# Five instead of four tiles of each chunk looked up by TensorE in the second layer of a graph network

### What does this kernel compute?

```python
x = x + _L0_gnn_ref(h, edge_index, ...)
h = jnp.maximum(_layernorm(x, axis=-1), 0.0)
x = x + _L1_gnn_ref(h, src, dst, edge_weight)
...
def _L1_gnn_ref(x, edge_src, edge_dst, edge_vals):
    B, K, C, D, E, H = (0.1, 5.0, 1.0, 5.0, 0.9, 0.1)
    f = B + x * (1.0 - x / K) * (x / C - 1.0)
    xi = x[edge_src]
    xj = x[edge_dst]
    msg = edge_vals[:, None] * xi * xj / (D + E_ * xi + H * xj)
    return f + jax.ops.segment_sum(msg, edge_src, num_segments=n)
```

### What was edited?

`PT[1]`, the number of tiles looked up in each chunk of the second layer, goes from 4 to 5, so GpSimd gathers 11. The fifth tile is a second unit: its product goes to columns 256 to 511 of the PSUM bank that also takes the folded rows (`p_folded[s]`), and its masked product to further space of `prod`. The columns of the lookup have one buffer for both parities, and the digits of the odd chunks lie in an unused end of `stat_m`. The semaphore counts follow: the ring of masked units is 4, both units of a chunk are waited for together, and `pick` also waits until the folded rows in its bank were copied.

```diff
--- before.py
+++ after.py
@@ -42,10 +42,10 @@
 
 STEPS = TILES // DC
 assert STEPS % DU == 1
-PT = {1: 4, 2: 12, 3: 3}
+PT = {1: 5, 2: 12, 3: 3}
 UNITS = {n: [(o, min(4, PT[n] - o)) for o in range(0, PT[n], 4)] for n in PT}
 UN = {n: len(UNITS[n]) for n in PT}
-RING = {1: 2, 2: 3, 3: 1}
+RING = {1: 4, 2: 3, 3: 1}
 DT = TILES // 8
 SG = 2
 SHARED = CT // OG - SG
@@ -343,9 +343,9 @@
         prod16 = prod[:, :, :, :].rearrange("p t a c -> p (t a c)").bitcast(F16)
         hid16 = hid[:, :, :].rearrange("p j e -> p (j e)").bitcast(F16)
         packed16 = packed[:, :, :, :, :].rearrange("p s t d c -> p (s t d c)").bitcast(F16)
-        oht = {1: part_of(hid16, 0, (2, B, PT[1] * EP))} | {
+        oht = {1: part_of(hid16, 0, (B, PT[1] * EP)).unsqueeze(1).to_broadcast((NP, 2, B, PT[1] * EP))} | {
             n: part_of(dig_p.bitcast(F16), 0, (2, B, PT[n] * EP)) for n in (2, 3)}
-        lob = {1: part_of(packed16, 0, (2, 2, PT[1] * EP))} | {
+        lob = {1: [part_of(t, at, (2, PT[1] * EP)) for t, at in ((packed16, 0), (dig_p.bitcast(F16), 2 * 2 * BT * R0))]} | {
             n: part_of(dig_g.bitcast(F16), 0, (2, 2, PT[n] * EP)) for n in (2, 3)}
         masked3 = (prod[:, :, :, :].rearrange("p t a c -> p (t a c)")[0:NP, 0:2 * PT[3] * EP]
                    .rearrange("p (r e) -> p r e", r=2))
@@ -364,11 +364,22 @@
         def unit_masked(n, u, s):
 
             o, tiles = UNITS[n][u]
-            slot = u if n == 2 else s
-            return part_of(prod16, slot * 8 * EP, (2, tiles * EP))
+            if n == 1:
+                return part_of(prod16, s * 8 * EP if u == 0 else (2 * 8 + s * 2) * EP, (2, tiles * EP))
+            return part_of(prod16, u * 8 * EP, (2, tiles * EP))
+
+        def digits_of(n, s):
+            return lob[1][s] if n == 1 else lob[n][:, s]
 
         def unit_picked(n, u, s):
+            if n == 1 and u == 1:
+                return p_folded[s][0:NP, 2 * EP:4 * EP].rearrange("p (q w) -> p q w", q=2)
             return picked[n][u if n == 2 else s][0:NP, :, 0:UNITS[n][u][1] * EP]
+
+        def units_done(n, u):
+
+
+            return UN[n] if n == 1 else u + 1
 
 
         zb = dig_p.bitcast(F32)[:, 0:2 * BT * R0].rearrange("p (b t f) -> p b t f", b=2, f=R0)
@@ -483,7 +494,7 @@
 
                             sp.wait_ge(s_masked[n], (2 * i + s) * UN[n] + (RING[n] - UN[n]))
                         at = bass.ds((i * (2 * CT) + (s * CT + CT - PT[n])) * EP, PT[n] * EP)
-                        sp.dma_start(lob[n][:, s], digits_t.rearrange("d t e -> d (t e)")[:, at].unsqueeze(0)
+                        sp.dma_start(digits_of(n, s), digits_t.rearrange("d t e -> d (t e)")[:, at].unsqueeze(0)
                                      .to_broadcast((NP, 2, PT[n] * EP))).then_inc(s_lob[n][s], 16)
 
                 def load_low2(i, s, first=False):
@@ -1342,9 +1353,9 @@
                     if blocks[0] == 0:
                         dve.wait_ge(s_lob[n][s], (i + 1) * 16)
 
-                        dve.wait_ge(s_picked[n], (chunk + 1) * UN[n])
+                        dve.wait_ge(s_picked[n], (chunk + (2 if n == 1 else 1)) * UN[n])
                     for b in blocks:
-                        last = v.tensor_scalar(oht[n][:, s, b, :], lob[n][:, s, 0, :], row_lo[:, b:b + 1], None,
+                        last = v.tensor_scalar(oht[n][:, s, b, :], digits_of(n, s)[:, 0, :], row_lo[:, b:b + 1], None,
                                                ALU.is_equal)
                     if blocks[-1] == B - 1:
                         last.then_inc(s_oht[n], 1)
@@ -1352,11 +1363,11 @@
                 def keep_high(n, s, chunk, u):
 
                     o, tiles = UNITS[n][u]
-                    dve.wait_ge(s_picked[n], chunk * UN[n] + (2 * UN[n] + u + 1))
-
-                    dve.wait_ge(s_folded[n], chunk * UN[n] + (u + 1))
+                    dve.wait_ge(s_picked[n], chunk * UN[n] + (2 * UN[n] + units_done(n, u)))
+
+                    dve.wait_ge(s_folded[n], chunk * UN[n] + units_done(n, u))
                     v.scalar_tensor_tensor(unit_masked(n, u, s),
-                                           lob[n][:, s, 1, o * EP:(o + tiles) * EP].unsqueeze(1)
+                                           digits_of(n, s)[:, 1, o * EP:(o + tiles) * EP].unsqueeze(1)
                                            .to_broadcast((NP, 2, tiles * EP)),
                                            row_high[:, 0:1], unit_picked(n, u, s), ALU.is_equal, ALU.mult
                                            ).then_inc(s_masked[n], 1)
@@ -1458,6 +1469,7 @@
                 free_rings(1)
                 dve.sem_inc(s_gfree[1], 2)
                 columns(1, 0, 0, 0, range(B))
+                keep_high(1, 0, 0, 1)
                 keep_high(1, 0, 0, 0)
                 spread_rows(1, C)
                 dve.sem_inc(s_ohs, 2 * SHARED)
@@ -1476,6 +1488,8 @@
 
                             dve.wait_ge(s_sfree[1], chunk + 1)
                             weigh(stat_m[:, s, 0], part_b[:, 0], i, s, 0)
+                        if k == 7 and more:
+                            keep_high(1, 1 - s, chunk + 1, 1)
                         if k == 8:
                             weigh(stat_m[:, s, 1], part_b[:, 1], i, s, 0)
 
@@ -1493,7 +1507,7 @@
                     if more:
                         keep_high(1, 1 - s, chunk + 1, 0)
 
-                        dve.wait_ge(s_masked[1], chunk + (RING[1] + 2))
+                        dve.wait_ge(s_masked[1], chunk * UN[1] + (RING[1] + 2 * UN[1]))
                     c.link(weigh(stat_m[:, s, 2], part_b[:, 2], i, s, 0))
                     dve.sem_inc(s_stat[1], 1)
 
@@ -1794,10 +1808,13 @@
             def pick(n, s, chunk, u):
 
                 o, tiles = UNITS[n][u]
-                if u == 0:
+                if n == 1 or u == 0:
                     pe.wait_ge(s_oht[n], chunk + 1)
-
-                pe.wait_ge(s_masked[n], chunk * UN[n] + (u + 1))
+                if n == 1:
+
+                    pe.wait_ge(s_put_in[1], chunk + 1)
+
+                pe.wait_ge(s_masked[n], chunk * UN[n] + units_done(n, u))
                 for q in range(2):
                     for b in range(B):
                         last = te.matmul(unit_picked(n, u, s)[:, q, :], tabs[:, b, q, :],
@@ -1807,8 +1824,8 @@
             def fold_unit(n, s, chunk, u):
 
                 o, tiles = UNITS[n][u]
-                pe.wait_ge(s_masked[n], chunk * UN[n] + (RING[n] + u + 1))
-                if u == 0:
+                pe.wait_ge(s_masked[n], chunk * UN[n] + (RING[n] + units_done(n, u)))
+                if n == 1 or u == 0:
 
                     pe.wait_ge(s_put_in[n], chunk + 1)
                 masked = unit_masked(n, u, s)
@@ -1823,8 +1840,10 @@
 
                 pe.wait_ge(s_rows, 2)
                 for s in range(2):
-                    pick(1, s, s, 0)
-                    fold_unit(1, s, s, 0)
+                    for u in (1, 0):
+                        pick(1, s, s, u)
+                    for u in (1, 0):
+                        fold_unit(1, s, s, u)
                 terms = ((0, 0), (0, 1), (0, 2))
                 with pe.Fori(0, PAIRS - 1) as i:
                     for s in range(2):
@@ -1834,9 +1853,11 @@
                         for g in range(CT // OG):
                             scatter_group(1, chunk, s, g, OG, 4, terms, stat_m, shared=True)
                             if g == 1:
-                                pick(1, s, chunk + 2, 0)
+                                for u in (1, 0):
+                                    pick(1, s, chunk + 2, u)
                         masks_used(1)
-                        fold_unit(1, s, chunk + 2, 0)
+                        for u in (1, 0):
+                            fold_unit(1, s, chunk + 2, u)
                 scatter(1, CHUNKS - 2, 0, 4, terms, stat_m, shared=True)
                 scatter(1, CHUNKS - 1, 1, 4, terms, stat_m, shared=True)
                 clear(last=True).then_inc(s_done, 1)
```

### What does the profiler show before the change?

One profiled execution on the slowest core, in us unless ns is written; L12 is line 12 of the kernel. 1 busy time (PEld: TensorE's weight loads), 2 busy tenths in 40 slices (PEclk: granted clock), 3 DMA queues, 4 the chain that ended last, 5 costly groups with the idle time before them and its releaser, 6 DMA issues. The chain is left out here.

```text
span 3724.0 us, 51387 instructions
## 1 busy us (share of the span) xinstructions
PE 2802.4 (75%) x14642; PEld 2216.6 (60%) x14642; DVE 2756.3 (74%) x5590; ACT 983.3 (26%) x1768; POOL 2487.6 (67%) x2607
## 2 busy tenths in 40 slices
PE   5448988888889704888888786888657878878883
PEld 5426666666666603777777675444326666666762
DVE  8677877778787719888877876888725677776764
ACT  0012322222323203665655552000001112111210
POOL 0387777777777457777777773555426777777774
PEclk8568889888888756999989888999858989889986
DMA  3020100101010013111110001333201121211110
GB/s 107 10 95 8 22 8 8 22 8 22 8 22 8 4 29 101 21 21 19 21 20 18 18 18 46 107 109 108 92 2 36 31 44 27 47 45 30 46 28 23
DMA packets 149957, 135.58 MB, mean 36 GB/s; under 512 B 66113, under 2 KB 131947, under 8 KB 146722
## 3 DMA queue, kind: packets, MB, share of 16 engines
q1 hardware_dynamic: 73378, 108.51, 9.5%
q0 software_dynamic: 76544, 26.67, 6.0%
HBM read 104.99 MB, written 30.02 MB: 36 GB/s over the span
## 5 line engine op out<-in xcount | busy, mean ns | idle before, releaser
L604 POOL DMA_INDIRECT gat<-table,istage x2050 | 2064.1, 1007 | 661.8 <-issue 580.3
L1680 PE MATMUL p_ends<-onehot,stat_m 128*112 128x448 bf16 x4000 | 1031.6, 425 | 178.7 <-DVEq L1444 134.7
L1680 PEld LDWEIGHTS p_ends<-onehot,stat_m 128*112 128x112 bf16 (+1 forms) x4000 | 944.1, 305 | 251.2 <-issue 174.8
L994 DVE TENSOR_SCALAR onehot<-iota_lo,lstage 128x448 bf16<-128x448 f16 x1200 | 416.0, 360 | 35.0 <-PE p_ends L1680 35.0
L773 ACT ACTIVATE hid<-p_pair,b1c 128x512 f32<-128x512 f32 x200 | 137.6, 688 | 677.3 <-PE p_pair L1929 677.3
L604 POOL DMA_INDIRECT gat<-table2f,istage x200 | 204.6, 1023 | 157.8 <-ACT wide L839 102.5
L1803 PE MATMUL p_pair<-stat_m,tabs 112*112 112x512 f16 x800 | 198.3, 392 | 63.4 <-DVE stat_m L1347 63.4
L1995 PE MATMUL p_ends<-stat_m,tabs 112*112 112x384 f16 x400 | 108.9, 435 | 152.6 <-DVE stat_m L1347 152.6
L1949 PE MATMUL p_pair<-w2t,hid 128*128 128x256 f32 x800 | 220.6, 426 | 1.6 <-DVEq L1594 1.6
L725 ACT ACTIVATE ea<-iota_lo,lstage 128x448 f16<-128x448 f16 x200 | 122.1, 658 | 373.5 <-PE p_ends L1680 306.9
L1929 PE MATMUL p_pair<-xt,w1z 128*128 128x256 f32 x800 | 207.4, 382 | 0.5 <-ACT xt L769 0.5
(11 more groups left out here) (295 smaller groups left out, 4683.7 us busy)
## 6 DMA issues: line engine op xcount, KB each, us to landing
onehot<-digits_t SPq DMA_DIRECT2D x100, 336.0 KB, 3.8
gat<-table,istage POOLq DMA_INDIRECT x2050, 2.3
running<-wide SPq DMA_DIRECT2D x15, 1280.0 KB, 4.7
stat_m<-starts SPq DMA_DIRECT2D x10, 1600.0 KB, 6.4
packed<-digits_t SPq DMA_DIRECT2D x50, 224.0 KB, 4.0
onehot<-digits_t SPq DMA_DIRECT2D x50, 168.0 KB, 4.0
starts<-wide SPq DMA_DIRECT2D x1, 8000.0 KB, 23.5
ea<-in_edge_attr_dram SPq DMA_DIRECT2D x50, 125.0 KB
```

The source lines that it names most:

```text
L604: pool.indirect_dma_start(row(s, t, d), None, table, bass.IndirectOffsetOnAxis(istage[:, s, d, t:t + 1], 0)).then_inc(s_gat[n][s], 16)
L994: row = v.tensor_scalar(onehot_row(4, g, 0, k), iota_lo[0:EP, :], lstage[:, s, 0, t:t + 1], None, ALU.is_equal)
L1680: last = te.matmul(acc, masks[:, s, q, :, g * og + k], onehot_row(ring, g, d, k), start=False, stop=False, skip_group_check=True)
```

### How long did it take before?

| what | value |
|---|---|
| median of 3 runs | 3725.97 us |
| profiled execution, own time | 3725.79 us |
| its span in the trace | 3724.0 us |
| TensorE busy / weight load | 2802.4 us (75%) / 2216.6 us (60%) |
| VectorE busy | 2756.3 us (74%) |
| GpSimd busy | 2487.6 us (67%) |
| ScalarE busy | 983.3 us (26%) |
| granted TensorE clock, mean | 0.834 |

### What was expected?

GpSimd's gathers bound the second layer; afterwards all three engines come within half a microsecond. At 15.8 us a chunk, 0.87 us less, 50 chunks take 43 us off 3726: 3683 us, range 3664 to 3706.

### Did it help?

The edit saved 1.8% of the run time.

| | before | after |
|---|---|---|
| median | 3724.39 us (3719.43 to 3730.21, 4 runs) | 3658.28 us (3654.67 to 3660.3, 4 runs) |
| ratio | | 0.9821, 95% interval 0.9804 to 0.9838 |
| span of the profiled execution | 3724.0 us | 3656.3 us |

The kernel is 66 us faster.

The account below looks back on a forecast made before the run.

Parts of the forecast that it names:

- GpSimd was the limit before: Second layer before the change: gathers on GpSimd set the pace without slack, 16.7 us a chunk; VectorE waits 1.9 us each.
- the additions: VectorE's extra work a chunk in the second layer: wider comparisons and a second masked product, 0.65 us.
- VectorE's floor: VectorE's need a chunk in the second layer without its wait for gathered rows: 16.7 - 1.9 = 14.8 us.
- The masked product of 256 elements: Second masked product on VectorE: about a quarter of 1273 ns plus a fixed part, 0.35 us a chunk.
- The four comparisons: VectorE comparisons of 640 instead of 512 columns: at most a quarter of 373 ns more each, 0.3 us in all.
- in the slower part GpSimd stays the limit at about 15.9: Second-layer chunks with a 17.26 us period: GpSimd still sets the pace, at about 15.9 us; elsewhere VectorE, 15.4 to 15.5.
- some mutual waiting: Allowance for engines waiting on each other in the second layer, included in the 15.8 us a chunk; no separate size given.
- TensorE fits: Second layer: TensorE gains eight matmuls, 0.75 us, and two small folds; needing about 15.1 of 17.26 us before, it barely fits.
- the way to the slower side: VectorE, TensorE and one-hots form one loop; 1.5 us added exceed 1.35 us gained, about 3733 us; slower given 0.03.

### Why the direction was right and the size wrong

**What set the outcome.** In the second layer the pace passed from GpSimd to VectorE. Before the change a period of that layer's loop took 16.51 us on average, and VectorE waited 83.6 us in all for gathered rows; after it a period takes 15.16 us, with no such wait, and 49 periods account for 66.3 us. Between 1600 and 2100 us VectorE is then busy for 467 of 500 us and waits for TensorE in no chunk, and the rows of a chunk are ready some 11 us before it takes them up. That VectorE sets the 15.16 us is shown from both sides: with one gather more taken away the period stayed at 15.15 us and the kernel at 0.9826 of the time before (the change itself: 0.9821), and with one VectorE instruction of 0.46 us left out it fell to 14.81 us.

**Right: GpSimd was the limit before.** The prediction read it from gathers and issue time that left no gap and from VectorE's wait in every chunk. With the lookup added but all twelve gathers kept, the wait was still there, 51.4 us, and the additions cost nothing; the kernel was even a little faster, 3721.8 against 3731.8 us.

**Right: VectorE's floor.** Period less wait gave 14.8 us without the additions. With the gather removed and nothing added, VectorE waited for no gather and the period was 14.76 us. The same reckoning is less exact with the lookup added and twelve gathers kept: 16.38 us less 1.05 us of wait is 15.33 us, where the kernel after the change took 15.16 us.

**Wrong, a term: the additions were put at 0.65 us on VectorE and cost 0.40 us.** The masked product of 256 elements takes 0.46 us, more than the 0.35 us forecast, but costs only 0.35 us of period. The four comparisons were priced at up to a quarter more each, 0.3 us together. They went from 373 to 393 ns on average, 0.08 us together (by the medians from 346 to about 381 ns, 0.14 us together): a quarter more columns made them 5 to 10% longer.

**Wrong, the main step: "in the slower part GpSimd stays the limit at about 15.9".** The prediction took the 17.26 us of one late period, subtracted a gather of 1.35 us, and held the rest for GpSimd's need. It was not. The kernel before ran 20 periods at 16.0 us and 24 at 17.3 us with the same instructions, and the extra 1.24 us, 30 us in all, was GpSimd's instructions stretched in fixed places of VectorE's cycle: twelve gathers took 13.0 instead of 12.1 us and the index copy 0.8 instead of 0.5 us. Which rhythm came hung on a transfer, the broadcast load of node-number digits for the lookup (224 KB on SyncE's queue). When it went out 0.7 us before the last gather of a chunk ended, that gather's rows landed about 2 us later, VectorE started later in GpSimd's cycle, and the cycle was shorter. With that load held back until VectorE had read the gathered rows, the kernel before ran at 17.3 us from the eighth period on and took 3751.9 instead of 3727.0 us. Once VectorE no longer waits for gathers, the slow rhythm is gone, in all four kernels with ten or eleven gathers: eleven gathers fitted into 15.16 us, and with the gather removed alone even into 14.76 us, where the prediction had 15.3 us for them at best. Not all stretching went: a gather took 1.07 us on average after the change and 1.06 us before, but the index copy fell from 0.65 to 0.27 us.

Of the 66.3 us, the first five periods give -1.7, the twenty at 16.0 us give 16.4, and the 24 slow ones 51.6. The prediction had 0.87 us a chunk throughout, from 16.67 to 15.8 us. Its end is 0.64 us too high: 0.25 us of that is the additions on VectorE, and the rest is GpSimd's supposed limit in the slower part together with "some mutual waiting", of which the trace shows VectorE waiting 0.18 us a chunk for ScalarE's one-hots. Its start is 0.16 us above the mean of 16.51 us, as its window left out the quick first periods; that 8 us brought the forecast nearer to the result by luck.

**Right: TensorE fits.** The prediction gave it 0.85 us more a period and found that this still fits. Its eight new matmuls of 128 columns take 0.61 us as one row of the timeline, where 0.75 us were forecast, and it still waits for VectorE's mask and weighted message.

**Did not come: the way to the slower side.** The prediction's rival was a loop of VectorE, TensorE and the one-hots on which each addition falls in turn, for about 3733 us. The period fell, and VectorE waited only 5.9 us for ScalarE's one-hots in 33 chunks and for nothing of TensorE's.

### What carries over to other kernels?

An engine whose instructions fill its time without a gap need not be the limit, and the time that it fills is not its need: take one unit of its work away and look, as the gap-free GpSimd here lost one of its eleven gathers with no effect. See also how long its results lie ready before they are used: some 11 us here. Before a gain is taken as "one unit less on the limiting engine", list the periods of the whole stage rather than one; two rhythms of the same code mean that part of the slower one is a collision and not need, and it may go when the limit passes elsewhere. What the other engine costs by itself, period less wait, was the good estimate here, to within 0.04 us in one case and 0.17 us in another.

### What did the runs show of the hardware that was not expected?

- A gather of 128 rows takes 0.94 us on GpSimd when VectorE is idle or in its reciprocal (0.94 to 0.95 us), and 1.48 to 1.64 us in fixed places of VectorE's cycle: 1.48 us when it starts during the edge-weight product, with the one-hots behind it, and 1.63 us when it starts 0.28 us into a weighing. In the kernel before, some 80 gathers start within a weighing, and each ends 0.81 to 0.92 us after it; 41 index copies do, and each ends 0.06 to 0.08 us after it. A gather that is under way when a weighing starts mostly keeps its length (median 0.96 us). These rows show a GpSimd instruction that starts within a weighing held until it ends. The Trainium skill, "SBUF — State Buffer", section "Who interferes with whom", has VectorE and GpSimd share a port pair that one of them locks for a whole instruction. The stretched gathers and copies (0.27 us after the change, 0.81 us in the slow rhythm) agree with it; for the gathers of 1.63 us and the copies of 0.81 us it is the weighing that holds them. What holds the gather of 1.48 us was not isolated. VectorE's weighing keeps its length in all this (1.06 to 1.09 us), while its short comparisons take from 332 to 554 ns.
- A broadcast load of 224 KB on SyncE's queue held the landing of a GpSimd gather up from 1.4 to about 3.6 us after the gather's instruction ended. The Trainium skill, "DMA: Bandwidth & Descriptors", section "Queues, rings and completion order", has each DMA engine take turns between its queues packet by packet; the later landing agrees with that.
- A delay made the kernel faster: holding that load back removed the late landing and cost 25 us, ratio 1.0059 (1.0038 to 1.0081). In the kernel before, without such a move, the step from 16.0 to 17.3 us also began with an early landing: the load went out at 1832.08 us, 0.7 us before the last gather ended, as always, but VectorE started 2.4 us after that end instead of 3.5 to 3.8 us, and the slow rhythm followed. Why the rows landed early this once is open.
